# A decoder layer on one core: five engine orders and the PSUM bank table written out anew

## The chip, the cores and the metric

The kernel runs on one core of a Trainium2 chip. The metric is the device time of one execution in microseconds (us), median of the runs; before the change it is 226.62 us (226.37 to 227.07, 3 runs). The core has five engines that run their own instruction lists and meet only at semaphores: TensorE (PE, with its weight loads as PEld), VectorE (DVE), ScalarE (ACT), GpSimd (POOL) and SyncE (SP, which here issues nearly all DMAs). TensorE writes its products into PSUM, which the kernel uses as 8 banks.

## The reference, cut to what matters

x is 16 tiles of 128 positions by 128 features. Every tile goes through the same chain (LN is layer norm, RMS a norm by root mean square times a weight):

```
x1 = x + scan(sigmoid(g)*tanh(v), decay sigmoid(d))      # g, v, d = linear(RMS(x)); scan along positions
x2 = x1 + causal attention, 16 heads of width 8          # qkv = linear(RMS(x1))
y1 = LN(x + x2 + Wout(silu(gate) * up))                  # gate, up = linear(RMS(x2)), width 512
y2 = LN(y1 + softmax(y1 Wq (ctx Wk)^T / sqrt(128) + mask) (ctx Wv + bv))
out = LN(y2 + sum over the 2 best of 8 experts of p_e * (y2 Wi_e) Wo_e)
```

## The kernel before, in words

One tile's work is cut into some 150 small functions (`gru_tanh(k)`, `scores(k, n)`, `ffn_down(k)`, ...), each an engine's instructions for tile k with the waits in front and one semaphore count behind. Nothing loops at run time: on each engine the calls stand in one long list written out by hand, and an engine does them strictly in that order. Tiles overlap because the lists mix calls of many tiles; tile 0 ends about when tile 9 begins its attention. Buffers are doubled (index k % 2) or in a ring of three (k % 3), and PSUM banks come from a table `HOME`, a digit string for each kind of fill; `bank_free` makes PE wait until the bank's last reader (table `READER`) is done.

The part the argument turns on is the score product. fp32 queries and keys are split into three bf16 parts each: `qk_high` and `qk_middle` on ACT (L1679, L1684), `qk_rest_of` on DVE (L2367) and `qk_low` on POOL (L531). `parts_save(k)` on SP stores the parts to a DRAM scratch (L325, L327), and `parts_stack(k)` loads them back as rows of `q_stack` and `k_stack` with six DMAs of 96 KB (L343, L344). Then PE makes four groups `scores(k, 0..3)` (L898, L900), DVE takes row maxima (`maxima`, L2373), POOL splits those into three bf16 parts (`max_split`, L512 to L518), PE turns them (`max_turn`, L908), ACT copies them (`max_copy`, L1702), and `max_stack(k)` on SP puts them into the stack (L351). Only then come `scores_turned(k, 0..3)` (L920), exponentials on ACT (L1707), the causal cut on POOL (`keep_causal`, L524) and `att_values` (L931). A stack of tile k can only be written when `scores_turned(k-3, 3)` has read the old one.

SP also issues every input load (L276), and `store(k)` (L355), which waits for tile k's result. All of them share SP's one list and one DMA queue. Other names: `power` (L464) is a POOL power for a norm's inverse root, `xat_residual` L507, `gru_decay` L494, `moe_add` L536 and L539, `xat_copy_probs` L1763 and `xat_values` L1029 (context attention), `moe_scale` L1786, `layernorm_apply` L2345.

Of the kernel before, what the change touches and what calls it, by code (L numbers as in the profile page):

```python
# [30 lines left out]
    "w_gru": "2",  # L31
    "gru_turn": "7455706504066707",
    "gru_gates": "7431366450220243",
    "ctx_turn": "6627551266212665",
    "gru_turn_back": "1360443042236564",
    "w_qkv": "7",
    "w_kq": "6",
    "w_ox": "4",
    "qkv_turn": "1477471341642702",
    "qk_project": "0475522332560402",  # L40
    "ctx_project": "5202401366532130",
    "v_project": "1510703113465040",
    "w_ei": "3",
    "w_ej": "6",
    "w_up": "4",
    "w_m0": "1",
    "w_gate": "2",
    "scores": "7375127346416464464006263177462347453702725737411561374136154741",
    "w_out": "1",
    "w_m1": "3",  # L50
    "max_turn": "0733676753272014",
    "probs": "1253375302654215141224305043056252132667606715514420064630475353",
    "att_values": "7115176432677644",
    "att_back": "2165553615073161",
    "att_turn": "7556512500323114",
    "att_project": "2150451511303176",
    "ffn_turn": "2311103401270355",
    "ffn_gate": "3135771537616652",
    "ffn_up": "2751004754337761",
    "ffn_down": "0456041034420435",  # L60
    "xat_turn": "4766266562723700",
    "xat_scores": "2701531432023504",
    "xat_turn_probs": "6211666161324675",
    "xat_values": "6764657031222315",
    "moe_turn": "7031353722563024",
    "moe_logits": "1046370767550127",
    "moe_experts_0": "4765762352145340",
    "moe_experts_1": "6230412652727353",
}
WEIGHTS = ("w_gru", "w_qkv", "w_kq", "w_ox", "w_ei", "w_ej", "w_up", "w_m0", "w_gate", "w_out", "w_m1")  # L70
# [63 lines left out]
def decoder_layer(nc, x, ctx, mask, w_mix, Wg, bg, Wv, bv, Wd, bd, w_attn, Wqkv, Wo, w_ffn, Wgate, Wup,  # L134
# [4 lines left out]
    with ExitStack() as stack:  # L139
# [111 lines left out]
        def after(eng, name, n):  # L251

            if n > 0:
                eng.wait_ge(S[name], n)

        def after_all(eng, *waits):

            for name, n in waits:
                after(eng, name, n)

# [12 lines left out]
        def _(sp):  # L273
# [17 lines left out]
            load_x(0)  # L291
            load(raw[:, R_GRU, :], Wg, "w_in_a")
            load(raw[:, R_GRU + 2, :], Wd, "w_in_a")
            for n, v in enumerate((bg, bv, bd)):
                load_column(3 + n, v, "w_col_a")
            load_column(1, w_attn, "w_col_q")
            load_x(1)
            load_ctx(0)
            load(raw_xk[:], xWk, "w_in_x")
            load(raw_xq[:], xWq, "w_in_x")  # L300
            load(raw[:, R_XWV, :], xWv, "w_in_o")
            load(raw[:, R_WO, :], Wo, "w_in_o")
            load_x(2)
            load_column(2, w_ffn, "w_col_f")
            load(raw[:, R_GATE:R_GATE + FF, :], Wgate.rearrange("(n p) k -> p n k", p=P), "w_in_g")
            load(raw[:, R_UP:R_UP + FF, :], Wup.rearrange("(n p) k -> p n k", p=P), "w_in_u")
            load(raw[:, R_WI:R_WI + EXPERTS, :], Wi.rearrange("e d h -> d e h"), "w_in_e")
            load(wmo_sb[:], Wmo.rearrange("e h d -> h e d"), "w_in_m")
# [47 lines left out]

            load_ctx(1)
# [6 lines left out]
            parts_save(2)  # L364
            max_stack(0)
# [4 lines left out]
            parts_save(4)  # L370
            max_stack(2)
# [3 lines left out]
            load_small()  # L375
            max_stack(3)
            parts_stack(5)
            load_x(3)
# [5 lines left out]
            parts_stack(7)  # L384
            max_stack(6)
            parts_save(8)
            parts_stack(8)
            max_stack(7)
            max_stack(8)
            parts_save(9)  # L390
            parts_stack(9)
            parts_save(10)
            max_stack(9)
            parts_stack(10)
            store(0)
            parts_save(11)
            store(1)
            store(2)
            parts_stack(11)
            parts_save(12)  # L400
            max_stack(10)
            parts_stack(12)
            parts_save(13)
            store(3)
            max_stack(11)
            parts_stack(13)
            parts_save(14)
# [22 lines left out]
        def _(pool):  # L430
# [30 lines left out]
            def power(src, dst, ready, k, rsd, used):  # L461

                after_all(pool, (ready, k + 1), (used, k - 1))
                nc.gpsimd.tensor_tensor(dst, src, neghalf[:], ALU.pow).then_inc(S[rsd], 1)  # L464

            def gru_power(k):
                b = k % 2
                power(ss[:, 0, b:b + 1], rs[:, 0, b:b + 1], "gru_ss", k, "gru_rs", "gru_xn")

            def qkv_power(k):  # L470
                b = k % 2
                power(ss[:, 1, b:b + 1], rs[:, 1, b:b + 1], "qkv_ss", k, "qkv_rs", "qkv_xn")

            def ffn_power(k):
                b = k % 2
                power(ss[:, 2, b:b + 1], rs[:, 2, b:b + 1], "ffn_ss", k, "ffn_rs", "ffn_xn")

            def ffn_ln_power(k):
                b = k % 2
                power(mv[:, 0, b, 1:2], lrs[:, 0, b:b + 1], "ffn_mv", k, "ffn_rs1", "ffn_y1")  # L480

            def xat_ln_power(k):
                b = k % 2
                power(mv[:, 1, b, 1:2], lrs[:, 1, b:b + 1], "xat_mv", k, "xat_rs", "xat_y2")

            def moe_ln_power(k):
                b = k % 2
                power(mv[:, 2, b, 1:2], lrs[:, 2, b:b + 1], "moe_mv", k, "moe_rs", "moe_out")

            def gru_decay(k):  # L490
                b = k % 2
                after_all(pool, ("gru_tanh", k + 1))

                nc.gpsimd.tensor_scalar(gru_a[:, b, :], gru_t[:, b, 2, :], 0.499, 0.5, ALU.mult, ALU.add).then_inc(S["gru_decay"], 1)  # L494

            def ffn_residual(k):
                b = k % 2
                after(pool, "att_x2", k + 1)
                after(pool, "ffn_z", k - 1)
# [9 lines left out]
            def max_split(k):  # L509
                b = k % 2  # L510
                after_all(pool, ("max_max", 4 * (k + 1)))
# [21 lines left out]
            def moe_add(k):  # L533
# [4 lines left out]
                after(pool, "moe_high", k - 1)  # L538
                nc.gpsimd.tensor_tensor(first_half[:, b, :], term_pairs[:, b, 0, :], term_pairs[:, b, 1, :], ALU.add).then_inc(S["moe_first"], 1)  # L539

            row_patterns()
            gru_power(0)
# [7 lines left out]
            gru_decay(2)  # L550
            gru_power(5)
            qk_low(0)
            qkv_power(1)
            qkv_power(2)
            gru_decay(3)
            gru_power(6)
            qk_low(1)
            causal_tiles()
            gru_power(7)
            gru_decay(4)  # L560
            qkv_power(3)
            gru_power(8)
            qk_low(2)
            gru_decay(5)
# [3 lines left out]
            gru_decay(6)  # L568
            qk_low(3)
            max_split(1)  # L570
            keep_causal(0, 0)
            keep_causal(0, 1)
# [6 lines left out]
            gru_decay(7)  # L579
            ffn_residual(0)  # L580
            qk_low(5)
            max_split(3)
            keep_causal(2, 0)
# [3 lines left out]
            gru_decay(8)  # L587
            gru_power(9)
            qk_low(6)
            qkv_power(7)  # L590
            ffn_residual(1)
            max_split(4)
            xat_residual(0)
            xat_ln_power(0)
            ffn_power(2)
            keep_causal(3, 0)
            gru_power(10)
            keep_causal(3, 1)
            ffn_ln_power(1)
            max_split(5)  # L600
            moe_add(0)
            qkv_power(8)
            qk_low(7)
            xat_residual(1)
            ffn_residual(2)
            keep_causal(4, 0)
            keep_causal(4, 1)
            xat_ln_power(1)
            ffn_power(3)
            ffn_residual(3)  # L610
            ffn_ln_power(2)
            xat_residual(2)
            max_split(6)
            gru_power(11)
            gru_power(12)
            keep_causal(5, 0)
            moe_ln_power(0)
            qk_low(8)
            keep_causal(5, 1)
            xat_ln_power(2)  # L620
            moe_add(1)
            ffn_power(4)
            ffn_ln_power(3)
            xat_residual(3)
            gru_decay(9)
            max_split(7)
            keep_causal(6, 0)
            ffn_residual(4)
            keep_causal(6, 1)
            gru_decay(10)  # L630
            moe_add(2)
            ffn_power(5)
            ffn_ln_power(4)
            qkv_power(9)
            xat_residual(4)
            ffn_residual(5)
            max_split(8)
            gru_power(13)
            xat_ln_power(3)
            gru_power(14)  # L640
            ffn_residual(6)
            ffn_power(6)
            qk_low(9)
            xat_ln_power(4)
            ffn_ln_power(5)
            keep_causal(7, 0)
            moe_ln_power(1)
            keep_causal(7, 1)
            gru_decay(11)
            moe_add(3)  # L650
            xat_residual(5)
            ffn_ln_power(6)
            qkv_power(10)
# [2402 lines left out]
```

## Time and profile before

| | before |
|---|---|
| median of 3 runs | 226.62 us |
| lowest, highest | 226.37, 227.07 us |
| span of the profiled execution | 224.5 us |
| mean granted TensorE clock | 0.994 |
| DMA, HBM traffic | 20.05 MB moved, 86 GB/s to and from HBM over the span |

The profiled execution's own time is its span of 224.5 us from the first to the last instruction; the median of the runs shown lies 2.1 us above it. A row of the timeline has the start in us, the duration, the engine, the line and operation, the tiles written and read, a count where neighbours are merged, and in brackets how long the engine stood idle before it and what ended that. PE rows are pipelined: neighbouring rows overlap, and the distance of their starts is what counts. The chain of waits is followed back from the last instruction; its rows are a start, a length and who had the time.

### The profile page before, as it was taken

How to read it: one execution, taken by the hardware profiler on the slowest of the kernel's cores; microseconds unless marked ns; L12 is line 12 of the kernel's file. 1: busy time of each engine (PE TensorE's matmuls, PEld its weight loads, DVE VectorE, ACT ScalarE, POOL GpSimd, SP SyncE). 2: the span in 40 equal slices, each digit the busy share in tenths (PEclk: the TensorE clock that was granted, in tenths of full speed). 3: DMA queues.
4: the chain of work that ended last, by engine and by line, in shares of the span. 5: the costliest groups of instructions: out<-in, count | busy, mean ns of one | idle time of the engine just before them, and what ended most of it. 6: DMA issues, size and time to landing. Idle time of an engine off the chain costs nothing.

```text
span 224.5 us, 6962 instructions
## 1 busy us (share of the span) xinstructions
PE 207.8 (93%) x2170; PEld 173.5 (77%) x2170; DVE 183.7 (82%) x667; ACT 172.1 (77%) x663; POOL 140.3 (62%) x302
## 2 busy tenths in 40 slices
PE   7889999999999999999999999999989999998840
PEld 3568988999988799799778988798786899884310
DVE  3573775579879789988998999989988897999984
ACT  4799988987798796889699889986668867646730
POOL 5464535637568775777468766975648847547452
PEclk9999999999999999999999999999999999999997
DMA  4988745555742324002400555445460000000001
GB/s 99 252 256 191 181 110 134 149 149 137 172 107 52 105 55 108 0 7 49 108 1 4 123 140 127 109 116 102 127 154 13 5 25 15 16 0 1 12 23 35
DMA packets 33716, 20.05 MB, mean 89 GB/s; under 512 B 20497, under 2 KB 31249, under 8 KB 33681
## 3 DMA queue, kind: packets, MB, share of 16 engines
q1 hardware_dynamic: 32992, 19.35, 34.2%
q8 instruction: 18, 0.29, 0.6%
q10 hardware_dynamic: 688, 0.26, 0.4%
q14 instruction: 18, 0.14, 0.3%
HBM read 14.16 MB, written 5.24 MB: 86 GB/s over the span
## 4 chain that ended last, share of the span: by engine, by line
PE 49%; DVE 14%; DMA 9%; SPq 8%; issue 7%; ACT 7%; POOL 5%; POOLq 0%; DVEq 0%; ACTq 0%
PE ps L966 8%; DMA k_stack<-qk_scratch 5%; PE ps L931 5%; PE ps L843 4%; PE ps L1048 4%; SPq L276 4%; PE ps L898 4%; PE ps L920 4%; PE ps L989 4%; DMA ctx_sb<-in_ctx_dram 3%; PE ps L900 2%; PE ps L877 2%; PE ps L857 2%; DVE acc L2488 2%; ACT probs L1707 2%
## 5 line engine op out<-in xcount | busy, mean ns | idle before, releaser
L2373 DVE TENSOR_REDUCE neg_max<-ps 128x4 f32<-128x512 f32 x64 | 43.1, 677 | 4.7 <-PE ps L900 4.4
L1707 ACT ACTIVATE probs<-ps 128x512 f32<-128x512 f32 x64 | 38.4, 606 | 4.8 <-PE ps L920 4.5
L464 POOL TENSOR_TENSOR lrs<-mv,neghalf 128x1 f32<-128x1 f32 x48 | 26.5, 553 | 24.0 <-DVE mv L2418 8.4
L464 POOL TENSOR_TENSOR rs<-ss,neghalf 128x1 f32<-128x1 f32 x48 | 27.1, 567 | 20.7 <-ACT junk L1626 20.5
L966 PE MATMUL ps<-xT,guT 128*128 128x128 f32 x256 | 34.0, 276 | 0.0
L1048 PE MATMUL ps<-w_moe,y2T 128*128 128x512 f32 x64 | 32.6, 599 | 0.4 <-ACT terms L1786 0.4
L966 PEld LDWEIGHTS ps<-xT,guT 128*128 128x128 f32 x256 | 31.2, 192 | 0.3
L524 POOL TENSOR_SCALAR_AFFINE_SELECT probs<-probs 128x600 f32<-128x600 f32 x32 | 24.2, 758 | 8.1 <-ACT probs L1707 7.8
L898 PE MATMUL ps<-k_stack,q_stack 125*128 125x128 bf16 x256 | 24.9, 219 | 1.3 <-DMA k_stack<-qk_scratch 1.3
L920 PE MATMUL ps<-q_stack,k_stack 128*128 128x128 bf16 x256 | 24.8, 219 | 0.0
L920 PEld LDWEIGHTS ps<-q_stack,k_stack 128*128 128x128 bf16 x256 | 18.8, 99 | 3.8 <-issue 2.3
L1786 ACT ACTIVATE terms<-ps,moe_c 128x128 f32<-128x128 f32 x64 | 18.2, 371 | 4.2 <-DVE moe_c L2483 4.0
L1631 ACT ACTIVATE xn<-x_all,rs 128x128 f32<-128x128 f32 x48 | 19.6, 413 | 2.2 <-POOL rs L464 1.9
L898 PEld LDWEIGHTS ps<-k_stack,q_stack 125*128 125x128 bf16 x256 | 18.1, 98 | 2.9 <-DMA k_stack<-qk_scratch 1.8
L900 PE MATMUL ps<-above,identb 128*128 128x296 bf16 x64 | 18.7, 292 | 0.0
L931 PE MATMUL ps<-probs,values 128*32 128x128 f32 x512 | 17.3, 276 | 0.1
L989 PE MATMUL ps<-outT,hidden 128*128 128x128 f32 x128 | 17.1, 277 | 0.1
L989 PEld LDWEIGHTS ps<-outT,hidden 128*128 128x128 f32 x128 | 15.8, 191 | 1.4 <-DVE hidden L2402 0.8
L1626 ACT ACTIVATE junk<-x_all 128x129 f32<-128x129 f32 x48 | 15.2, 320 | 1.9 <-DVE x_all L2361 0.7
L531 POOL TENSOR_TENSOR qk_parts<-qk_rest,qk_parts 128x256 bf16<-128x256 f32 x16 | 11.0, 687 | 7.4 <-ACT qk_parts L1684 7.3
L931 PEld LDWEIGHTS ps<-probs,values 128*32 128x32 f32 x512 | 13.1, 109 | 3.1 <-issue 1.5
L536 POOL TENSOR_TENSOR term_pairs<-terms 128x256 f32<-128x256 f32 x16 | 11.6, 727 | 4.7 <-ACT terms L1786 4.6
(156 smaller groups left out, 584.9 us busy)
## 6 DMA issues: line engine op xcount, KB each, us to landing
q_stack<-qk_scratch SPq DMA_DIRECT2D x48, 96.0 KB
k_stack<-qk_scratch SPq DMA_DIRECT2D x48, 96.0 KB
qk_scratch<-qk_parts SPq DMA_DIRECT2D x16, 192.0 KB, 2.2
ctx_sb<-in_ctx_dram SPq DMA_DIRECT2D x4, 256.0 KB, 3.5
qk_scratch<-qk_parts SPq DMA_DIRECT2D x16, 64.0 KB, 2.4
out_dram<-x_all SPq DMA_DIRECT2D x16, 64.0 KB, 1.6
x_all<-in_x_dram SPq DMA_DIRECT2D x2, 256.0 KB, 3.1
raw<-in_L_ffn_Wi_dram SPq DMA_DIRECT2D x1, 512.0 KB, 6.0
```

The costliest lines, as they stand in the source:

```text
L464: nc.gpsimd.tensor_tensor(dst, src, neghalf[:], ALU.pow).then_inc(S[rsd], 1)
L524: nc.gpsimd.affine_select(out=later, in_=later, compare_op=ALU.is_ge, fill=0.0, base=MROWS, pattern=[[0, 2 * QUARTER], [1, P - MROWS]], ch ...
L898: nc.tensor.matmul(home[:, h, :], q_stack[0:SROWS, r, QUARTER * n + h, :], k_stack[0:SROWS, r, QUARTER * n + h, :], start=(h == 0), stop=F ...
L900: nc.tensor.matmul(home[:, :, MROWS + 1:P], identb[:], above[:, :, MROWS + 1:P], start=False, stop=True).then_inc(S["max_scores_ps"], 1)
L920: last = nc.tensor.matmul(home[:, j, :], k_stack[:, r, h, :], q_stack[:, r, h, :], start=True, stop=True)
L931: last = nc.tensor.matmul(view("att_values", k)[COLS * j:COLS * j + COLS, r, :], values[:, b, t, QUARTER * r + j, :], probs[:, b, 2 * r + ...
L966: last = nc.tensor.matmul(view(fill, k)[:, n, :], guT[:, g, n * P:(n + 1) * P], xT[:, 1, b, :], start=True, stop=True)
L989: last = nc.tensor.matmul(view("ffn_down", k)[:, 0, :], hidden[:, b, n, :], outT[:, n, :], start=(n == 0), stop=(n == FF - 1))
L1048: nc.tensor.matmul(as_one(view(fill, k)), y2T[:, b, :], w_moe[:, 4 * n:4 * n + 4, :], start=True, stop=True).then_inc(S[("moe_m0_ps", "moe ...
L1631: nc.scalar.activation(xn[:, n, b, :], src, ACT.Copy, scale=rs[:, n, b:b + 1]).then_inc(S[done], 1)
L1707: nc.scalar.activation(probs[:, b, n, :, :], view("probs", 4 * k + n), ACT.Exp, scale=HD ** -0.5).then_inc(S["att_p"], 1)
L2373: nc.vector.tensor_reduce(neg_max[:, b, QUARTER * n:QUARTER * n + QUARTER], view("scores", 4 * k + n), AX_X, ALU.max, negate=True).then_in ...
```

## The change

Every engine's list of calls is written in a new order, and `HOME` has new digits. No call is added or taken away: ACT, DVE, POOL and PE have the same calls as before (485, 510, 226 and 543), and SP's loads, which stood as plain lines at the head of its list, become functions of their own, so that each has a place in the list; `load_small`, which issued three loads, is split into `load_mask`, `load_wr` and `load_xbv`. Waits that another wait already implies are left out (PE's instructions that only wait go from 381 to 333, POOL's from 131 to 33, DVE's stay at 116, SP's at 61, ACT's go from 92 to 95).

```diff
 HOME = {
-    "gru_turn": "7455706504066707",
+    "gru_turn": "1201355622320764",
...
-            load_x(0)
-            load(raw[:, R_GRU, :], Wg, "w_in_a")
...
+            def load_wg():
+                load(raw[:, R_GRU, :], Wg, "w_in_a")
...
-            def load_small():
+            def load_mask():
                 load(mask_sb[:], mask, "w_small")
+
+            def load_wr():
                 load(wr_sb[:], Wr, "w_small")
+
+            def load_xbv():
                 load(xbv_sb[:], xbv.rearrange("(a n) -> a n", a=1).to_broadcast([P, P]), "w_small")
...
             parts_save(5)
-            load_small()
             max_stack(3)
+            load_x(3)
             parts_stack(5)
-            load_x(3)
             parts_save(6)
...
             parts_save(14)
             max_stack(12)
             parts_stack(14)
+            parts_save(15)
+            max_stack(13)
             store(4)
-            parts_save(15)
-            store(5)
-            max_stack(13)
             parts_stack(15)
             max_stack(14)
+            store(5)
             max_stack(15)
...
             def att_values(k):
                 b = k % 2
-                after(pe, "max_v", k + 1)
                 after(pe, "att_kept", 2 * (k + 1))
```

On SP, around the stack of tile 5 (`q_stack` and `k_stack` from `qk_scratch`), the list before is:

```order
L325 DMA qk_scratch<-qk_parts 128x6x128
L327 DMA qk_scratch<-qk_parts 128x2x128
L276 DMA mask_sb<-in_mask_SxS_fk_dram 128x128
L276 DMA wr_sb<-in_L_ffn_Wr_dram 128x8
L276 DMA xbv_sb<-in_L_xattn_bv_dram 128x128
L351 DMA q_stack<-nmT 3x16x128
L343 DMA q_stack<-qk_scratch 24x2048
...
L344 DMA k_stack<-qk_scratch 24x2048
L276 DMA x_all<-in_x_dram 128x6x128
```

And in the new list, the same place:

```order
L344 DMA qk_scratch<-qk_parts 128x6x128
L346 DMA qk_scratch<-qk_parts 128x2x128
L370 DMA q_stack<-nmT 3x16x128
L271 DMA x_all<-in_x_dram 128x6x128
L362 DMA q_stack<-qk_scratch 24x2048
...
L363 DMA k_stack<-qk_scratch 24x2048
```

The three small loads have moved forward, past earlier stacks, and the load of x's last six tiles (384 KB) now stands ahead of tile 5's six stack loads instead of behind them.

On POOL, where tile 12's low part is made (`qk_parts<-qk_rest,qk_parts`), the list before is:

```order
L507 TENSOR_TENSOR y1b<-y,xbv_sb 128x128
L524 AFFINE_SELECT probs<-probs 128x8x75
L531 TENSOR_TENSOR qk_parts<-qk_rest,qk_parts 128x2x128
L512 CAST nm_parts<-neg_max 128x16
L514 TENSOR_TENSOR nm_rest<-neg_max,nm_parts 128x16
L516 CAST nm_parts<-nm_rest 128x16
L518 TENSOR_TENSOR nm_parts<-nm_rest,nm_parts 128x16
L464 TENSOR_TENSOR lrs<-mv,neghalf 128x1
L494 TENSOR_SCALAR gru_a<-gru_t 128x128
L507 TENSOR_TENSOR y1b<-y,xbv_sb 128x128
```

In the new list:

```order
L551 TENSOR_TENSOR y1b<-y,xbv_sb 128x128
L556 CAST nm_parts<-neg_max 128x16
L558 TENSOR_TENSOR nm_rest<-neg_max,nm_parts 128x16
L560 CAST nm_parts<-nm_rest 128x16
L562 TENSOR_TENSOR nm_parts<-nm_rest,nm_parts 128x16
L540 TENSOR_SCALAR gru_a<-gru_t 128x128
L551 TENSOR_TENSOR y1b<-y,xbv_sb 128x128
L575 TENSOR_TENSOR qk_parts<-qk_rest,qk_parts 128x2x128
L503 TENSOR_TENSOR rs<-ss,neghalf 128x1
L503 TENSOR_TENSOR lrs<-mv,neghalf 128x1 x2
```

Tile 12's low part has moved behind the split of tile 10's maxima (four rows), tile 15's decay and tile 8's residual; on DVE `qk_rest_of(12)` likewise stands behind the last two `maxima` of tile 10, and `qk_rest_of(13)` behind three of tile 11 instead of ahead of them all.

At the end of POOL's list stand, before:

```order
L464 TENSOR_TENSOR lrs<-mv,neghalf 128x1
L536 TENSOR_TENSOR term_pairs<-terms 128x256
L539 TENSOR_TENSOR first_half<-term_pairs 128x128
L464 TENSOR_TENSOR lrs<-mv,neghalf 128x1 x3
L536 TENSOR_TENSOR term_pairs<-terms 128x256
L539 TENSOR_TENSOR first_half<-term_pairs 128x128
L464 TENSOR_TENSOR lrs<-mv,neghalf 128x1
```

and now:

```order
L503 TENSOR_TENSOR lrs<-mv,neghalf 128x1 x3
L580 TENSOR_TENSOR term_pairs<-terms 128x256
L582 TENSOR_TENSOR first_half<-term_pairs 128x128
L503 TENSOR_TENSOR lrs<-mv,neghalf 128x1
L580 TENSOR_TENSOR term_pairs<-terms 128x256
L582 TENSOR_TENSOR first_half<-term_pairs 128x128
L503 TENSOR_TENSOR lrs<-mv,neghalf 128x1 x2
```

The last tile's sum of expert terms (L536, L539) now stands ahead of tile 14's last power instead of behind it.

## Rows read from the trace of the kernel before

**Rows 1.** The page's first part: busy time by engine.
```profile
PE 207.8 (93%) x2170; PEld 173.5 (77%) x2170; DVE 183.7 (82%) x667; ACT 172.1 (77%) x663; POOL 140.3 (62%) x302
```
**Rows 2.** Busy time of each engine in stretches; the first row names the columns.
```profile
core 0: us, PE busy (x) PEld busy (x) DVE busy (x) ACT busy (x) POOL busy (x), PEclk, DMA share, GB/s
22.40:140.30 117.90, 116.83 (x1331) 103.09 (x1330) 98.69 (x332) 100.26 (x390) 76.53 (x166) 1.00 0.39 96
140.30:174.00 33.70, 32.14 (x406) 26.66 (x404) 30.30 (x106) 25.46 (x93) 23.50 (x52) 1.00 0.43 103
174.00:202.00 28.00, 27.75 (x286) 24.55 (x284) 24.80 (x101) 19.09 (x70) 17.42 (x36) 1.00 0.04 12
```
**Rows 3.** The chain of waits from 140 to 172 us: start, length, who.
```profile
145.73 3.45 DMA qk_scratch<-qk_parts
...
151.19 3.85 DMA k_stack<-qk_scratch
155.09 0.40 PE ps L898 x4
...
158.33 1.88 SPq L344
...
160.66 2.77 DMA k_stack<-qk_scratch
163.48 0.40 PE ps L898 x4
...
166.52 3.97 DMA k_stack<-qk_scratch
```
**Rows 4.** Who waited for whom, PE alone: total us, times, longest.
```profile
PE ps L898 <- DMA k_stack<-qk_scratch: 1.3, 3, 0.9
```
**Rows 5.** PE's timeline where it waits outside the stacks, and at tile 5's.
```profile
17.75 0.33 PE L843 MATMUL ps<-ident,ctx_sb 128*128 128x128 f32 x1 [0.35 <-DMA ctx_sb<-in_ctx_dram]
...
59.92 0.38 PE L898 MATMUL ps<-k_stack,q_stack 125*128 125x128 bf16 x4
...
113.55 0.49 PE L1029 MATMUL ps<-ctx_kv,xat_pT 128*128 128x128 f32 x2 [0.44 <-ACT xat_pT L1763]
...
147.68 0.39 PE L898 MATMUL ps<-k_stack,q_stack 125*128 125x128 bf16 x4
```
**Rows 6.** ACT's timeline ahead of the wait at 113.55.
```profile
111.72 1.14 ACT L1786 ACTIVATE terms<-ps,moe_c 128x128 f32<-128x128 f32 x4 [1.07 <-DVE moe_c L2483]
```
**Rows 7.** SP's timeline around tile 5's stack.
```profile
50.85 1.43 SPq L276 DMA_DIRECT2D wr_sb<-in_L_ffn_Wr_dram  x1
...
55.80 0.36 SPq L344 DMA_DIRECT2D k_stack<-qk_scratch  x1
56.21 0.41 SPq L276 DMA_DIRECT2D x_all<-in_x_dram  x1
```
**Rows 8.** DMA issues: count, KB each, us to landing.
```profile
x_all<-in_x_dram SPq DMA_DIRECT2D x1, 384.0 KB, 4.2
```
**Rows 9.** POOL's timeline around tile 12's low part.
```profile
136.50 0.67 POOL L531 TENSOR_TENSOR qk_parts<-qk_rest,qk_parts 128x256 bf16<-128x256 f32 x1
...
138.18 0.22 POOL L518 TENSOR_TENSOR nm_parts<-nm_rest,nm_parts 128x16 bf16<-128x16 f32 x1
...
140.43 0.36 POOL L494 TENSOR_SCALAR gru_a<-gru_t 128x128 f32<-128x128 f32 x1
140.87 0.45 POOL L507 TENSOR_TENSOR y1b<-y,xbv_sb 128x128 f32<-128x128 f32 x1
```
**Rows 10.** SP's timeline, the last of tile 12's stack.
```profile
142.37 0.36 SPq L344 DMA_DIRECT2D k_stack<-qk_scratch  x1
```
**Rows 11.** DVE's work by line: busy us, mean ns, idle before.
```profile
L2345 DVE TENSOR_SCALAR x_all<-z,mv,lrs 128x128 f32<-128x128 f32 x16 | 6.3, 391 | 1.1 <-POOL lrs L464 1.1
```
**Rows 12.** POOL's timeline near the end.
```profile
217.94 0.55 POOL L464 TENSOR_TENSOR lrs<-mv,neghalf 128x1 f32<-128x1 f32 x1 [0.58 <-DVE mv L2514]
218.46 0.72 POOL L536 TENSOR_TENSOR term_pairs<-terms 128x256 f32<-128x256 f32 x1
```
**Rows 13.** ACT's timeline near the end.
```profile
217.19 1.14 ACT L1786 ACTIVATE terms<-ps,moe_c 128x128 f32<-128x128 f32 x4 [0.89 <-DVE moe_c L2483]
```

More of the change, by code:

```diff
@@ L63 @@
[L63 to L68, printed above, removed]
+    "w_gru": "0",
+    "gru_turn": "1201355622320764",
+    "gru_gates": "0250405206343545",
+    "ctx_turn": "1251272725616740",
+    "w_qkv": "3",
+    "gru_turn_back": "4616202200303662",
+    "w_kq": "0",
+    "w_ox": "4",
+    "qkv_turn": "6734257026174141",
@@ new lines @@
+    "qk_project": "3736063326605144",
+    "ctx_project": "4246334034637417",
+    "w_ei": "6",
+    "w_gate": "1",
+    "w_up": "3",
+    "v_project": "6071546544105040",
+    "w_m0": "7",
+    "w_out": "1",
+    "scores": "4534013442022206311767132173347117105636613750367764136254314642",
+    "w_ej": "5",
+    "w_m1": "5",
+    "max_turn": "2573333530407126",
+    "probs": "1064630327040475513703003472250254770640474731276201155243562252",
+    "att_values": "3775473633766712",
+    "att_back": "6332765433533472",
@@ L355, in store @@
                 sp.dma_start(out[k], x_all[:, k, 0:P]).then_inc(S["stored"], 16)
+            load_x(0)
+            load_wg()
+            load_wd()
+            load_bias(0)
+            load_bias(1)
+            load_bias(2)
+            load_norm_q()
+            load_x(1)
+            load_ctx(0)
+            load_xk()
+            load_xq()
+            load_xv()
+            load_wo()
+            load_x(2)
+            load_norm_f()
+            load_gate()
+            load_up()
+            load_wi()
+            load_wm()
             load_ctx(1)
@@ L1103, in _ @@
-            scores(0, 2)
-            w_out()
-            scores(0, 3)
-            gru_gates(6)
-            ctx_turn(7)
-            w_m1()
+            gru_turn(5)
+            qkv_turn(1)
+            w_gate()
+            qk_project(1)
+            w_up()
+            gru_gates(4)
+            gru_turn(6)
+            gru_gates(5)
+            v_project(0)
+            w_m0()
+            gru_turn_back(3)
+            gru_gates(6)
+            qkv_turn(2)
+            v_project(1)
+            ctx_project(2)
@@ new lines, in _ @@
+            qk_project(2)
+            gru_turn_back(4)
+            w_out()
+            scores(0, 0)
+            ctx_project(3)
+            scores(0, 1)
+            scores(0, 2)
+            ctx_turn(4)
+            qkv_turn(3)
+            ctx_turn(5)
+            w_ej()
+            scores(0, 3)
+            qk_project(3)
+            ctx_turn(6)
+            ctx_turn(7)
+            ctx_project(4)
+            w_m1()
+            ctx_project(5)
+            max_turn(0)
+            gru_turn_back(5)
@@ L1231, in _ @@
+            scores_turned(4, 2)
+            scores_turned(4, 3)
+            att_back(3)
+            xat_values(1)
+            scores_turned(5, 0)
+            scores_turned(5, 1)
+            ffn_down(2)
+            qkv_turn(8)
+            scores_turned(5, 2)
+            gru_turn(10)
+            scores(6, 1)
+            att_turn(3)
+            att_values(4)
+            scores_turned(5, 3)
+            moe_turn(1)
+            qk_project(8)
+            xat_turn(2)
             att_project(3)
[L1232 removed]
+            moe_logits(1)
@@ L1283, in _ @@
             xat_scores(3)
-            scores(8, 1)
             ffn_down(4)
-            gru_turn_back(9)
+            ctx_turn(15)
+            att_values(6)
+            ctx_project(13)
+            gru_turn(11)
+            xat_turn_probs(3)
+            att_back(6)
             scores(8, 2)
-            v_project(7)
             moe_experts(2, 1)
-            att_values(6)
-            max_turn(7)
+            xat_values(3)
+            xat_turn(4)
+            scores(8, 3)
+            scores_turned(7, 0)
@@ L1634, in gru_squares @@
                 b = k % 2
+                after(act, "gru_rs", k - 1)
                 for n, (first, _) in enumerate(X_LOADS):
@@ L1641, in gru_normalize @@
                 b = k % 2
-                normalize(k, x_all[:, k, 0:P], 0, "gru_rs", "gru_xn")
+                after(act, "gru_rs", k + 1)
+                normalize(k, x_all[:, k, 0:P], 0, "gru_xn")
             def gru_copy(k):
@@ L1650, in gru_tanh @@
                 b = k % 2
+                after(act, "gru_decay", k - 1)
+                after(act, "gru_xs", k - 1)
                 if k == 0:
@@ L1661, in qkv_squares @@
                 b = k % 2
-                after_all(act, ("gru_x1", k + 1))
+                after(act, "gru_x1", k + 1)
                 squares(x1_all[:, k, 0:P + 1], 1, b, "qkv_ss")
@@ L1666, in qkv_normalize @@
                 b = k % 2
-                normalize(k, x1_all[:, k, 0:P], 1, "qkv_rs", "qkv_xn")
+                after(act, "qkv_rs", k + 1)
+                normalize(k, x1_all[:, k, 0:P], 1, "qkv_xn")
             def qkv_copy(k):
@@ L1683, in qk_middle @@
                 after(act, "qkv_rest", k + 1)
+                after(act, "parts_saved_%d" % b, 32 * (k // 2))
                 nc.scalar.copy(qk_parts[:, b, :, 1, :], qk_rest[:, b, :, :]).then_inc(S["qkv_mid"], 1)
@@ L1690, in v_copy @@
                     act.wait_ge(S["const_dve"], 3)
-                after(act, "att_vT_ps", k - 1)
                 for t in range(2):
@@ L1725, in ffn_normalize @@
                 b = k % 2
-                normalize(k, x1_all[:, k, 0:P], 2, "ffn_rs", "ffn_xn")
+                after(act, "ffn_rs", k + 1)
+                normalize(k, x1_all[:, k, 0:P], 2, "ffn_xn")
             def ffn_copy(k):
```

1885 lines of the change are left out of this document (917 added, 968 removed).

## The prediction

> **What bounds the kernel now.** I read the busy line of the page first, then busy time in stretches, then the chain of waits, then PE's waits, and last the timelines of the places where PE stands idle and where the lists change. The busy line shows PE at 207.8 us of 224.5 and DVE at 183.7 as the next [rows 1]. The stretches tell where the rest is. From 22.4 to 140.3 us PE is busy 116.83 of 117.90, so all waits there together are 1.07 us; from 174 to 202 it is busy 27.75 of 28.00; between them, from 140.3 to 174, it is busy 32.14 of 33.70 and idle 1.56 [rows 2]. Nothing in the change alters PE's own work, so over those 180 us it can win at most about 2.9 us of idle time, and where it doesn't meet idle time it can only lose.
>
> In the middle stretch the end is not set by PE. The chain of waits goes from the save of a tile's parts (3.45 us at 145.73) through a stack load (3.85 at 151.19) to four score matmuls, then through SP's issues, one of them 1.88 us long, and two more stack loads of 2.77 and 3.97 us [rows 3]. That is a ring of SP, one DMA queue and PE, with POOL's low parts in front of each save. Of PE's idle time 1.3 us in three waits, the longest 0.9, is for a `k_stack` [rows 4]. Elsewhere the waits are single: 0.35 us for the context tile at 17.75, 0.44 us for `xat_pT` at 113.55 [rows 5]. The first 22 us (loads, first tile) and the last 22 us (the last tile's chain across DVE, POOL and ACT) are bound by latency.
>
> **The change part by part.** The same calls remain, so the sum is made of waits only. It is made against the profiled execution's span of 224.5 us; the median lies 2.1 us above that and I keep this distance.
>
> (a) *Start.* The context turn that waits 0.35 us for its load [rows 5] stands behind another group of scores in the new list. That wait goes if the group in front is ready; but the scores need tile 0's stack, and ACT has two squares of other tiles ahead of tile 0's chain. Bounds: all of the wait gained, −0.35, to about as much lost, +0.35. I take −0.1, nearer to nothing, since the first tile is a chain of latencies.
>
> (b) *Load of x past tile 5's stack.* Before, the load's issue takes 0.41 us at 56.21, right behind the last of the six stack issues at 55.80 [rows 7], and it lands 4.2 us later [rows 8], at 60.4. PE uses the stack at 59.92 and does not wait [rows 5]. In the new list the stack is the last of the two. If the queue takes both in the same total time and the new last lands at 60.4 plus the moved issue of 0.41, PE waits 60.8 − 59.92 = 0.9 us. That is the upper bound. But the three small loads have left this place, of which the issue of `wr_sb` alone took 1.43 us [rows 7], so that x can be on its way while the stack still waits for the save of its parts. Lower bound 0; I take +0.2. The Trainium skill's page "DMA: Bandwidth & Descriptors", section "Two DMAs through the same engine are not ordered", says that descriptors of one queue on one DMA engine start in order but are pipelined. By that rule the stack's packets stand behind all 384 KB of x and this term would be its upper bound, +0.9, and the whole sum 0.0 in place of −0.7; no row of before shows that order of the two, the moved small loads speak against the full price, and I give it room as rival D below.
>
> (c) *ACT ahead of the context values.* PE's 0.44 us at 113.55 ends with ACT's copy of `xat_pT` [rows 5]. In front of that copy ACT does four expert scalings that had waited 1.07 us for `moe_c` [rows 6]. In the new list the copy stands ahead of them, so what it waited for is no longer in its way, and 1.07 is more than 0.44: −0.4 (bounds −0.44 and 0). Late next there are the scalings, for which the expert matmuls have other PE work between.
>
> (d) *The middle stretch.* Four edits act on one ring.
> First, tile 12's low part (0.67 us at 136.50) moves behind the split of tile 10's maxima (ends 138.18 + 0.22 = 138.40), a decay of 0.36 and a residual of 0.45 [rows 9]. If none of these waits, it starts (138.40 − 137.17) + 0.36 + 0.45 = 2.0 us later. If decay and residual can only run when they ran before, it starts at 140.87 + 0.45 = 141.3, 4.8 us later. Queued behind it are the save of tile 12, its six stack loads, and in the same queue the save of tile 13. The last stack load of tile 12 was issued at 142.37 [rows 10]; with 2.77 to 3.97 us to landing, as for the stacks in the chain [rows 3], it was there at 145.1 to 146.3, and PE used it at 147.68 [rows 5]: a margin of 1.4 to 2.5 us. So a delay of 2.0 costs 0 to 0.6, one of 4.8 costs 2.3 to 3.4. For the likeliest I take the small delay, as POOL has free time (23.50 busy of 33.7 in the next stretch [rows 2]), at +0.5.
> Second, tile 13's low part comes a little sooner for tile 13's own wait: −0.2 (bounds −0.4 and +0.4, one row of 0.36 or 0.45 either way).
> Third, on SP tile 15's save goes ahead of two stores, and on PE a group of turned scores of tile 12 now runs ahead of tile 14's first scores, which fills part of what PE waits for: −0.5, out of the longest single wait, 0.9 [rows 4] (bounds −0.9 and 0).
> Fourth, the 1.88-us issue at 158.33 is on the chain; its like take 0.36 [rows 10], so 1.5 us are in excess. If it was an accident of one moment, that comes back in part: −0.5 (bounds −1.5 and 0; it overlaps the waits of the third edit).
> Net of (d): +0.5 − 0.2 − 0.5 − 0.5 = −0.7.
>
> (e) *DVE in 174 to 202.* Four small calls of the experts' routing and norm have moved behind tile 15's last maxima. The largest of them, the norm's application, takes 0.39 us [rows 11], so the four are at most 1.6 us, and DVE has 28.00 − 24.80 = 3.2 us free there [rows 2]. That cover hides most of it: +0.2; if it is gone, +1.6.
>
> (f) *End.* The last tile's sum of terms, at 218.46, stood behind tile 14's last power, 0.55 us at 217.94 [rows 12], and now stands ahead of it. But ACT makes those terms only by 217.19 + 1.14 = 218.33 [rows 13], so the sum can start 218.46 − 218.33 = 0.13 us sooner: −0.1 (bounds −0.13 and 0). The rest of that chain is the same.
>
> (g) *Banks and left-out waits.* With the new bank digits a fill can wait for another reader than before. PE's whole idle time from 22.4 to 140.3 us is 1.07 [rows 2], so there is little to gain, and a new wait would be of the size of the single ones, 0.44 [rows 5]. Waits that are left out were on sequencers that kept PE busy 99% there, so they give nothing that shows. 0, bounds −0.3 and +0.5.
>
> Sum: −0.1 + 0.2 − 0.4 − 0.7 + 0.2 − 0.1 + 0 = −0.9, and as (d)'s third and fourth share one wait I give 0.2 back: −0.7. Span 223.8, median 223.8 + 2.1 = 225.9 us.
>
> **Rivals.**
> *B, the stacks are no longer waited for.* All 1.3 us of waits [rows 4] go and so do the single ones: −1.3 − 0.1 − 0.4 − 0.1 + 0.4 for (b) and (e) = −1.5, 225.1 us. For it: the long issue is alone in that stretch, and PE gets other work ahead of the stack of tile 14. Against it: save, landing and load remain 3 to 4 us each [rows 3], and tile 12 begins later.
> *C, slower: tile 12's late part.* Its delay passes the margin of 2.5 us at the latest, PE waits at `scores(12, 0)` or `scores(13, 0)`, and as every later stack waits for the one three tiles ahead and shares one queue, nothing of it is given back: the middle of 0.6 and 3.4 is 2.0, and (d)'s gains of 1.2 are lost, with the other terms at −0.2: +1.8, 228.4 us. For it: decay and residual ran at 140.43 and 140.87 before, and they now stand in front. Against it: in front of POOL's new order the same work may be ready sooner.
> *D, x eats the gain.* (b) at its upper bound and one bank wait of 0.44 [rows 5] make −0.7 + 0.7 + 0.4 = +0.4: 227.0 us, no change that can be told.
>
> **How the numbers follow.** A measurement here can tell about 0.3%, 0.68 us, so faster means under 225.94. Forecast 0.45, with a range of its own of 225.3 to 226.5, of which half is faster and half the same (0.23 and 0.22); B 0.20, faster; C 0.25, slower; D 0.10, the same. Faster 0.43, same 0.32, slower 0.25. For 8 in 10 the range has to reach B and some of its overshoot (224.4) and the middle of C (228.4).
>
> **What would show it.** (a) No wait for the context turn near 18 us. (b) A wait of `scores(5, 0)` for `k_stack` near 60 us: none or a few tenths if right, near 0.9 by D. (c) `xat_values(5)` without its 0.44. (d) The waits for `k_stack` on PE fewer or shorter than 1.3 us in all, none at tile 12, and PE's idle time from about 140 to 174 at 0.9 instead of 1.56; by C a wait of 1 us or more at tile 12 or 13. All of SP's issues in that stretch under 1 us if the long one was an accident. (e) PE as busy as before after 174 us. (f) The same length from PE's last matmul to the end. The forecast is wrong if PE's idle time in the middle stretch is over 2 us, or if a wait appears before 140 us at a place that had none.

## The result, and the profile after

The changed kernel takes 232.38 us (median of 4 runs, 231.87 to 233.20) against 226.50 us (4 runs): ratio 1.026, 95% interval 1.023 to 1.028. It is 5.9 us slower; the forecast was 225.9, and the upper end of the range 228.4. The profiled execution, which is the slowest of the four (233.20), has a span of 231.5 us against 224.5 before.

The page's busy line, and TensorE's granted clock in 40 slices of 5.8 us (9 is 90% of full speed or more):

```profile
PE 215.2 (93%) x2170; PEld 177.3 (77%) x2170; DVE 181.4 (78%) x667; ACT 171.8 (74%) x663; POOL 141.0 (61%) x302
```
```profile
PEclk9999999999999999999999999999999999996776
```

PE has the same 2170 matmuls and is busy 7.4 us longer; the 64 expert matmuls alone take 37.2 us against 32.6 (the page's row of L1087, L1048 before). The last four slices show where the clock is below full speed. In the stretches of [rows 2] little has changed (PE busy 116.51 of 117.90 us up to 140.3, against 116.83); it even has no idle time left from 174 to 202 us:

```profile
140.30:174.00 33.70, 32.08 (x373) 26.32 (x372) 28.78 (x102) 24.68 (x91) 21.38 (x48) 1.00 0.43 109
174.00:202.00 28.00, 28.00 (x310) 24.36 (x308) 24.07 (x96) 18.54 (x67) 18.50 (x38) 1.00 0.05 12
```

The end in steps of 2 us (columns as in [rows 2]; behind the length stand PE's busy time and, third from the right, its clock):

```profile
206.00:208.00 2.00, 1.97 (x9) 1.13 (x8) 1.90 (x11) 1.57 (x7) 1.41 (x4) 1.00 0.14 40
208.00:210.00 2.00, 0.60 (x4) 0.33 (x3) 2.00 (x11) 0.88 (x4) 1.92 (x4) 1.00 0.01 1
210.00:212.00 2.00, 1.60 (x6) 0.99 (x6) 1.84 (x9) 0.69 (x3) 1.13 (x3) 0.66 0.02 4
212.00:214.00 2.00, 2.00 (x5) 0.96 (x5) 1.30 (x10) 0.56 (x3) 0.00 (x0) 0.50 0.11 33
214.00:216.00 2.00, 2.00 (x6) 1.31 (x6) 1.31 (x8) 1.49 (x7) 0.47 (x1) 0.50 0.00 0
...
222.00:224.00 2.00, 2.00 (x4) 0.92 (x3) 0.23 (x1) 1.14 (x4) 0.70 (x2) 0.50 0.00 0
```

And the same end in the kernel before:

```profile
206.00:208.00 2.00, 1.64 (x7) 0.66 (x5) 2.00 (x11) 0.63 (x4) 1.92 (x5) 1.00 0.02 4
208.00:210.00 2.00, 1.83 (x9) 1.08 (x8) 1.76 (x14) 1.32 (x8) 0.11 (x1) 1.00 0.00 0
210.00:212.00 2.00, 1.57 (x4) 0.49 (x3) 1.78 (x13) 1.37 (x6) 1.30 (x3) 1.00 0.11 33
```

Before, PE has small pauses all along, but always some work between them, and the clock stays at 1.00 until PE is done (its last matmul ends at 217.00). After, PE runs almost without a pause until 208 us, is busy 0.60 of the next 2 us, and then the clock is at 0.50 (1.2 GHz) from 212 to beyond 216, and again at 222. PE's timeline shows what that does to the expert matmuls (L1087, two to a call):

```profile
208.56 0.46 PE L1058 MATMUL ps<-ctx_kv,y1T 128*128 128x128 f32 x2 [0.45 <-ACT y1T L1795]
209.97 0.33 PE L886 MATMUL ps<-ident,y 128*128 128x128 f32 x1 [0.95 <-DVE y L2387]
...
211.91 2.07 PE L1087 MATMUL ps<-w_moe,y2T 128*128 128x512 f32 x2
...
219.59 0.33 PE L886 MATMUL ps<-ident,y 128*128 128x128 f32 x1 [1.68 <-DVE y L2387]
220.28 0.39 PE L1079 MATMUL ps<-wr_sb,y2T 128*128 128x8 f32 x2 [0.35 <-ACT y2T L1811]
220.53 4.52 PE L1087 MATMUL ps<-w_moe,y2T 128*128 128x512 f32 x6
```

And before:

```profile
205.72 1.02 PE L1048 MATMUL ps<-w_moe,y2T 128*128 128x512 f32 x2
...
214.11 0.33 PE L843 MATMUL ps<-ident,y 128*128 128x128 f32 x1 [0.98 <-DVE y L2345]
...
215.04 1.96 PE L1048 MATMUL ps<-w_moe,y2T 128*128 128x512 f32 x4
```

Two of them take 2.07 us at 211.91; before, two took 1.02 (at 205.72) and the last four 1.96 (at 215.04). The row at 219.59 is `moe_turn(15)`, which ran at 214.11 before. It waits for tile 15's norm on DVE, which in DVE's list stands behind tile 13's sum, and that sum waited for expert matmuls at the low clock. Behind `moe_turn(15)` stand six expert matmuls where there were four, and the call in their middle, `moe_experts(14, 1)`, is awaited by DVE, whose list is in order, so that tile 15's sum waits behind tile 14's. The chain of waits:

```profile
214.84 3.09 PE ps L1087 x4
217.96 1.14 DVE acc L2532 x4
219.19 0.36 DVE y L2387
...
220.67 3.31 PE ps L1087 x4
224.00 1.13 DVE acc L2532 x4
...
226.35 0.55 POOL lrs L503
```

The sum of tile 14 begins at 224.00, when tile 14's second expert call is done; tile 15's follows only after it, at 226.41. All of the loss is there by PE's last matmul, which ends at 225.05, 8.0 us later than before; from it to the end of the span it is 6.4 us against 7.5.

### The profile page after: what moved, and what is told of

The parts are those of the page before. It is cut to its first block, busy times and chain, and to the rows that moved or that the text cites. A ratio compares the mean times of both kernels' runs of the same rounds, so it can differ in the third digit from the quotient of the medians.

```text
span 231.5 us, 6819 instructions
## 1 busy us (share of the span) xinstructions
PE 215.2 (93%) x2170; PEld 177.3 (77%) x2170; DVE 181.4 (78%) x667; ACT 171.8 (74%) x663; POOL 141.0 (61%) x302
## 4 chain that ended last, share of the span: by engine, by line
PE 68%; DMA 11%; SPq 6%; DVE 6%; issue 4%; ACT 2%; POOL 2%; POOLq 0%; DVEq 0%; ACTq 0%
PE ps L1087 11%; PE ps L1008 10%; DMA k_stack<-qk_scratch 7%; PE ps L973 6%; PE ps L886 6%; PE ps L1030 6%; PE ps L941 5%; PE ps L963 4%; DMA qk_scratch<-qk_parts 4%; PE ps L943 3%; SPq L362 2%; PE ps L823 2%; PE ps L1069 2%; SPq L363 2%; PE ps L900 2%
## 5 line engine op out<-in xcount | busy, mean ns | idle before, releaser
L2415 DVE TENSOR_REDUCE neg_max<-ps 128x4 f32<-128x512 f32 x64 | 42.6, 682 | 8.7 <-PE ps L943 8.5
L1749 ACT ACTIVATE probs<-ps 128x512 f32<-128x512 f32 x64 | 37.1, 603 | 4.1 <-PE ps L963 4.0
L1087 PE MATMUL ps<-w_moe,y2T 128*128 128x512 f32 x64 | 37.2, 676 | 0.0
L941 PEld LDWEIGHTS ps<-k_stack,q_stack 125*128 125x128 bf16 x256 | 18.6, 98 | 5.7 <-DMA k_stack<-qk_scratch 3.8
L963 PE MATMUL ps<-q_stack,k_stack 128*128 128x128 bf16 x256 | 22.6, 219 | 0.0
L963 PEld LDWEIGHTS ps<-q_stack,k_stack 128*128 128x128 bf16 x256 | 18.1, 98 | 4.8 <-issue 2.7
```

Source lines behind the costliest of these rows:

```text
L941: nc.tensor.matmul(home[:, h, :], q_stack[0:SROWS, r, QUARTER * n + h, :], k_stack[0:SROWS, r, QUARTER * n + h, :], start=(h == 0), stop=F ...
L963: last = nc.tensor.matmul(home[:, j, :], k_stack[:, r, h, :], q_stack[:, r, h, :], start=True, stop=True)
L1087: nc.tensor.matmul(as_one(view(fill, k)), y2T[:, b, :], w_moe[:, 4 * n:4 * n + 4, :], start=True, stop=True).then_inc(S[("moe_m0_ps", "moe ...
L1749: nc.scalar.activation(probs[:, b, n, :, :], view("probs", 4 * k + n), ACT.Exp, scale=HD ** -0.5).then_inc(S["att_p"], 1)
L2415: nc.vector.tensor_reduce(neg_max[:, b, QUARTER * n:QUARTER * n + QUARTER], view("scores", 4 * k + n), AX_X, ALU.max, negate=True).then_in ...
```

## The experiments

Twelve kernels ran; each ratio, with its 95% interval, is to the kernel before on the same chip. Theory 1 is the clock, theory 2 the order of the end as such, theory 3 that everything is lost ahead of 200 us.

**The two ends exchanged.** The lists were cut at the same calls (PE behind `ffn_down(14)`, about 196 us), and the rest put into the other kernel's order. Of the changed kernel with the end of before:

> The changed kernel with the calls behind ffn_down(14) on PE, ffn_silu(15) on DVE, moe_copy(11) on ACT and ffn_ln_power(13) on POOL put back into the order of before, the banks of these PE fills taken from before, and nine waits that the other version leaves out written in again. Theory 1 and 2: the end is as short as before, only what was lost ahead of 200 us stays: before + 2 to 2.5 us, 228.5 to 229. Theory 3: 232 as the changed kernel.

Measured: 228.83 against 226.50, ratio 1.010 (1.007 to 1.013). Of the kernel before with the changed kernel's end:

> The kernel before with only the calls behind the same four cuts put into the order of the changed kernel, banks as before. Theory 1 and 2: the end is as long as in the changed kernel, before + 4 to 5 us, 230.5 to 231.5; by theory 1 with a clock of 0.50 in part of the last 20 us. Theory 3: 226.5, as before.

Measured: 230.20 against 226.50, 1.016 (1.013 to 1.020), a little under the 230.5 to 231.5 expected, with PE busy 0.82 us from 206 to 208 and the clock at 0.55 in the mean of 210 to 212 us:

```profile
208.00:210.00 2.00, 1.34 (x6) 0.86 (x7) 1.91 (x10) 0.83 (x5) 0.97 (x2) 1.00 0.01 4
210.00:212.00 2.00, 2.00 (x7) 1.39 (x6) 1.55 (x10) 1.09 (x7) 0.00 (x0) 0.55 0.11 33
```

So the end costs 3.7 us and what lies ahead of it 2.3, together 6.0 where 5.9 were measured; by the intervals each of the two is known to some 0.8 us. Theory 3 falls.

**PE's end alone.**

> The kernel before with only PE's calls behind ffn_down(14) put into the order of the changed kernel; DVE, ACT and POOL keep theirs. If PE's list alone opens the idle stretch (expert matmuls done early, little left to fill): before + 3 to 5 us, 229.5 to 231.5, with the clock at 0.50 for several us near 210. If the order of DVE and ACT is what makes PE wait: within 1 us of before, 226 to 227.5, clock 1.00.

Measured: 233.83, 1.030 (1.025 to 1.034), outside what either reading expected: PE's list alone costs more (7.3 us) than with the lists of DVE, ACT and POOL that belong to it. It is enough to open the gap and to lower the clock, but it also sets lists against each other that don't fit, so it prices nothing.

**The gap filled.** Extra matmuls whose result nobody reads, in the changed kernel:

```diff
+            warm_into("xat_scores", 15, 2)
             xat_scores(15)
+            warm_into("moe_turn", 13, 5)
             moe_turn(13)
...
+            warm_into("moe_turn", 15, 5)
             moe_turn(15)
```

> The changed kernel with 14 extra bf16 matmuls (128x512, operands that are there from the start, each into the bank of the fill that comes next) put into PE's list where its last 25 us stand idle: 2 ahead of xat_scores(15), 5 ahead of moe_turn(13), 2 ahead of moe_logits(13), 5 ahead of moe_turn(15). Theory 1 (the idle stretch of PE from 208 to 210 us makes the granted clock fall from 1.00 to 0.50, and the slow clock is what stretches the end): the clock stays at 1.00 to the last expert matmul, these take 1.0 us a pair and not 2.07, and the time falls by 3.5 to 5 us, to 227.5 to 229. Theory 2 (the end is longer because tile 15's context attention comes 2.6 us later behind the expert matmuls, the clock is a side effect): the time falls by 1 us at most, to 231 or more. Theory 3 (all is lost in the stacks before 200 us): no change, 232.

Measured: 232.28, 1.023 (1.019 to 1.026): no gain, so as it stands theory 2's number. The profile says that the test was spoilt. The clock held where the fill worked, and fell behind a new pause, which the fill itself made by waiting for its bank's reader. The six executions bear it out: the two with a mean clock of 0.993 and 0.995 took 230.70 and 230.49 us, the four at 0.976 to 0.984 took 231.94 to 233.95. In the profiled one (0.976):

```profile
216.34 2.32 PE L825 MATMUL ps<-warm 128*128 128x512 bf16 x5 [2.37 <-ACT terms L1840]
...
219.67 4.56 PE L1094 MATMUL ps<-w_moe,y2T 128*128 128x512 f32 x6
```
```profile
214.00:216.00 2.00, 0.00 (x0) 0.00 (x0) 1.90 (x11) 0.85 (x4) 1.39 (x4) 1.00 0.00 0
216.00:218.00 2.00, 1.66 (x4) 0.59 (x5) 1.39 (x6) 0.29 (x2) 1.25 (x3) 0.59 0.10 31
```

So it was done again, into a bank that nothing else uses in that stretch:

> The changed kernel with 19 extra bf16 matmuls (128x512) in PE's last 25 us, this time all into bank 3, which no fill of the last 25 us uses, so that they wait for nobody: 2 ahead of xat_scores(15), 5 ahead of moe_turn(13), 1 ahead of moe_logits(13), 10 ahead of moe_turn(15), 1 ahead of moe_logits(15). In the run before, the five for moe_turn(15) waited 2.4 us for the reader of their bank and the clock fell there. Theory 1 (the fall of the clock to 0.50 stretches the end): the clock stays at 1.00 to the last expert matmul, the last six take 2.8 to 3.0 us instead of 4.5, moe_turn(15) starts near 217 instead of 219.6, and the time is 229.5 to 230.5, 2 to 3 us under the changed kernel. Theory 2 (order alone): 231.5 to 232.5, whatever the clock does.

Measured: 230.31, 1.016 (1.012 to 1.020), as theory 1 expected, about 2.1 us under the changed kernel. The clock is 1.00 in every stretch until PE is done, `moe_turn(15)` starts at 217.37, and the last six take 2.82 us:

```profile
214.44 2.32 PE L824 MATMUL ps<-warm 128*128 128x512 bf16 x10
217.37 0.33 PE L892 MATMUL ps<-ident,y 128*128 128x128 f32 x1 [0.61 <-DVE y L2398]
...
218.30 2.82 PE L1093 MATMUL ps<-w_moe,y2T 128*128 128x512 f32 x6
```
```profile
218.00:220.00 2.00, 1.95 (x6) 1.09 (x7) 1.33 (x10) 0.56 (x4) 1.92 (x4) 1.00 0.11 33
```

So there are 19 matmuls more, and the kernel is faster.

**The opposite: less work.** In the kernel before, four expert calls are each replaced by a shorter matmul:

```diff
+                if (k, n) in ((11, 1), (12, 0), (12, 1), (13, 0)):
+                    nc.tensor.matmul(as_one(view(fill, k)), warm[:, 0:P], warm[:], start=True, stop=True).then_inc(done, 1)
+                    return
...
```

> The kernel before with less work on PE: the expert matmuls (11,1), (12,0), (12,1) and (13,0) are each replaced by one bf16 matmul of the same shape on other operands, 0.2 us in place of 0.86 (the experts' share of these tiles is left out). It has 2.6 us less to do on PE between 202 and 208 us, so PE stands idle there. Theory 1: the granted clock falls to 0.50 a little later, and the kernel is slower for having less work, 227.5 to 229.5. Theory 2 (idle time is harmless): 225.5 to 226.5, clock 1.00 to the end of PE.

Measured: 227.99 against 226.42, 1.006 (1.003 to 1.009): slower by 1.6 us for 2.6 us less work, as theory 1 expected. The clock falls behind two stretches with little work, and is at 0.50 from 210 to 214 us:

```profile
204.00:206.00 2.00, 0.61 (x3) 0.21 (x2) 1.90 (x11) 1.88 (x9) 1.86 (x4) 1.00 0.00 0
206.00:208.00 2.00, 1.30 (x7) 0.72 (x7) 2.00 (x11) 0.41 (x2) 1.92 (x4) 1.00 0.01 4
208.00:210.00 2.00, 1.70 (x6) 0.76 (x6) 1.80 (x11) 1.23 (x7) 0.97 (x3) 0.58 0.00 0
```

**The other part of the end: one call.**

```diff
+            moe_experts(14, 1)
             moe_turn(15)
             moe_logits(15)
             moe_experts(15, 0)
-            moe_experts(14, 1)
             moe_experts(15, 1)
```

The call's bank in `HOME` changes with it.

> The changed kernel with one call moved: moe_experts(14,1), two matmuls, goes ahead of moe_turn(15), where PE waits 1.7 us, instead of standing between the two expert calls of tile 15; its bank is 3 in place of 5, since moe_turn(15) uses 5. If the last six matmuls in a row are part of the price (1.0 us more at full clock, up to 1.7 us at half, ahead of the last sum): 230.5 to 231.5. If the start of moe_turn(15) alone decides: 232 to 232.5.

Measured: 230.49, 1.017 (1.013 to 1.021), 1.9 us under the changed kernel. Its clock fell too, but for a shorter time, and not a second time before PE was done, so this gain is in part the clock's; four matmuls are left behind `moe_logits(15)`, at full clock:

```profile
212.00:214.00 2.00, 2.00 (x7) 1.48 (x6) 1.47 (x10) 1.04 (x7) 0.00 (x0) 0.50 0.11 33
214.00:216.00 2.00, 2.00 (x4) 0.75 (x3) 1.82 (x11) 0.74 (x4) 1.18 (x2) 0.65 0.00 0
216.00:218.00 2.00, 1.26 (x3) 0.20 (x2) 1.70 (x8) 1.14 (x4) 1.07 (x2) 1.00 0.00 0
```

```profile
219.01 1.96 PE L1087 MATMUL ps<-w_moe,y2T 128*128 128x512 f32 x4
```

Both edits together:

> The changed kernel with both edits that brought it about 2 us each: moe_experts(14,1) ahead of moe_turn(15) (into bank 4), and 14 extra bf16 matmuls into bank 6 (2 ahead of xat_scores(15), 5 ahead of moe_turn(13), 1 ahead of moe_logits(13), 5 ahead of moe_turn(15), 1 ahead of moe_logits(15)). If both edits work by the same thing, the granted clock in the last 20 us: their gains do not add, 229.7 to 230.5. If the six expert matmuls at the end have a price of their own (two of them, 0.9 us at full clock, now stand in the gap): 229.0 to 229.7. If they add in full: 228.5. The rest over before, 226.5, is then the order ahead of 200 us (1.2 us by the start of ffn_down(14)) and the rest of the end's order.

Measured: 228.74 against 226.79, 1.009 (1.006 to 1.013): 3.6 us under the changed kernel. The clock is again 1.00 until PE is done, so the step from the filled kernel to this one (230.31 to 228.74) prices the call with the clock held: some 1.5 us, though the two intervals just overlap.

```profile
216.00:218.00 2.00, 1.17 (x7) 0.36 (x5) 1.89 (x9) 1.14 (x4) 1.06 (x2) 1.00 0.00 0
```

The end's 3.7 us are accounted for within the noise, 2.1 for the clock and some 1.5 for the call. What is left over before, 2.0 us, agrees with what the exchange of the ends left.

**What is lost ahead of the end.** First SP's list alone:

> The kernel before with only SP's list taken from the changed kernel: the small loads earlier, x's last load ahead of tile 5's stack, tile 15's save ahead of the two stores. By the steps (b) and (d) of the prediction: -0.3 us, 226.0 to 226.7. If what the changed kernel loses ahead of 200 us (2.2 us by the two runs that exchange the ends) comes from the transfers in the shared queue: 228 to 229. If it comes from the orders of PE and of the compute engines: 226 to 227.

Measured: 228.37, 1.010 (1.007 to 1.013). The number is the one expected if the shared queue were the cause, but its trace tells of something else. One wait is new:

```profile
PE ps L965 <- DMA q_stack<-nmT: 1.5, 1, 1.5
PE ps L943 <- DMA k_stack<-qk_scratch: 1.3, 3, 0.7
```

The new list has `parts_save(8)` ahead of `max_stack(6)`. With the other engines of before, tile 8's parts are not there in time, the maxima of tile 6 queue behind them (issued at 82.51 instead of 79.46), and PE waits 1.54 us at `scores_turned(6, 0)`. The changed kernel, whose other lists are made for it, has no such wait. The wait for the context tile has grown too, from 0.4 to 0.9 us; that too is gone in the changed kernel. The waits for `k_stack` in this run are as before, 1.3 us [rows 4], and `scores(5, 0)` does not wait. So the run shows no price of (b) and no gain of SP's part of (d), and does not find the 2.2 us. Then the new order up to 145 us, and from there that of before:

> The changed kernel's orders and banks for all calls that it has done by 145 us, and from there the order and banks of before on every engine (SP too); nine waits that the changed kernel leaves out are written in again. The two runs that exchange the ends leave 2.2 us that the changed kernel loses elsewhere. If it loses them ahead of 145 us: 228.3 to 229. If they arise in the stacks of tiles 13 to 15 behind 145 us: 226.5 to 227. By the profiles so far (PE stands 0.5 to 0.75 us behind at 140 us, mean of three against three): 227 to 227.5.

Measured: 230.71, 1.020 (1.016 to 1.024): more than any reading expected, and inconclusive. The seam made a wait of 2.8 us of its own, of PE for a bank that DVE still read:

```profile
PE ps L889 <- DVE acc L2541: 2.8, 1, 2.8
```

This part stays open. `ffn_down(14)` starts at 196.0, 195.5, 197.5 and 196.8 us in four profiled kernels with the front of before, and at 198.4, 196.4, 197.2, 198.1, 198.2 and 198.5 in six with the new front: means 196.4 and 197.8. So some 1.3 us seem to be lost by then, but the two groups overlap, and no single wait was found that explains it. Where the other 1.0 is was not found either.

**A version that beats both.** If idle time is filled where PE waits, in the kernel before:

```diff
-            scores(14, 0)
             xat_values(9)
             scores_turned(12, 3)
+            ffn_down(10)
+            scores(14, 0)
             scores(14, 1)
-            ffn_down(10)
```

and so at six other places:

> The kernel before with seven places of PE's list changed, each by one to three calls that stood right behind a waiting call and now stand ahead of it (ahead of ctx_turn(4), xat_values(5), xat_turn(7), gru_turn_back(15), scores(13,0), scores(14,0) and scores(15,0); other banks than the waiting call's). In the trace of before PE waits 0.3 to 1.0 us at each, 3.8 us together. If idle time of PE sets the end up to 174 us: 1.5 to 2.5 us faster, 224 to 225. If the ring of parts, saves and stacks sets it (a stack is awaited the longer, the sooner PE comes): no change, 226 to 227. If calls put ahead are themselves late, or what waits for the postponed call becomes late: 227 to 228.5.

Measured: 225.31 against 226.79, 0.994 (0.991 to 0.996), 1.5 us faster, the least that was expected if PE's idle time sets the end. The waits for `k_stack` are gone from its list, and PE's idle time from 140.3 to 174 us is 0.43 us against 1.56 [rows 2]:

```profile
140.30:174.00 33.70, 33.27 (x420) 27.72 (x418) 30.51 (x107) 26.39 (x96) 24.52 (x53) 1.00 0.42 104
```

> The kernel before with only three of the seven places of the run that filled PE's gaps: one, three and two calls ahead of scores(13,0), scores(14,0) and scores(15,0). With all seven it was 1.5 us faster. If the stacks' waits were the part that counts (1.75 us of the 3.8): 225.5 to 226. If the four other places gave it: 226.4 to 226.8, since what PE gains at a stack it then waits for elsewhere.

Measured: 225.80 against 226.43, 0.999 (0.997 to 1.001). The medians differ by 0.6 us, as expected if the stacks counted, but the interval holds no change: the three stacks alone are not shown to gain, all seven places are. PE's idle time from 140.3 to 174 us fell to 0.37 us here too, while from 174 to 202 it rose from 0.25 to 0.44, so part of what was gained at the stacks was lost again behind them.

## Why the prediction was wrong

The step that failed first is (f), with its sentence "The rest of that chain is the same", and behind it two claims at the start: that the last 22 us "are bound by latency", and that "Nothing in the change alters PE's own work". PE's own order behind 200 us had no term at all, and PE's busy time, taken as fixed, rose by 7.4 us. The runs put 3.7 us there: 2.1 for the clock and some 1.5 for `moe_experts(14, 1)`. The stretch that (f) did price, from PE's last matmul to the end, became 1.0 us shorter, where 0.1 was forecast. The prediction counted idle time of PE as something that is worth what it lasts. At the end it is worth more, since PE's speed afterwards hangs on it. The trace of before held the clue, a clock of 1.00 to PE's last matmul, with PE busy 1.57 to 1.83 of every 2 us from 206 to 212, but I took the mean clock of 0.994 for a constant.

A second step failed, and its cause stays open: the terms (a) to (d) with (g), the front. They were forecast at −0.8 together. The new front with the old end took 228.83 us, 2.3 over before, which is above the range's upper end of 228.4, though its interval (228.0 to 229.5) reaches into it. So the range may not have held even with the front's error alone. The prediction's own sign for the middle did not warn of it: PE's idle time from 140.3 to 174 us was 1.62 us, not over 2, but not the 0.9 of the forecast either.

- (a) The wait for the context tile at 17.75 is gone; one of 0.25 us on DVE at 17.17 has come. As forecast, near nothing.
- (b) Upper bound not reached: x was issued at 52.16, 1.2 us ahead of the first of the stack's issues at 53.35, since the small loads had left; `scores(5, 0)` ran at 60.07 without a wait. The rule of the Trainium skill's page "DMA: Bandwidth & Descriptors", section "Two DMAs through the same engine are not ordered", made +0.9 here, and the trace shows no wait. That does not speak against the order of starts, only against the price I put on it.
- (c) Right: the 0.44 us at 113.55 [rows 5] has no successor at `xat_values(5)`.
- (d) The delay of tile 12's low part was 3.15 us, between the bounds of 2.0 and 4.8, and made no wait: `scores(12, 0)` ran at 149.86, 2.2 us later than before, and PE had other work until then. That is rival C's place, so C was not what made it slower. The gain did not come either. No issue of SP in that stretch is over 0.8 us any more, but the waits for `k_stack` rose from 1.3 to 2.5 us in four. The longest is tile 14's, whose last load was issued at 160.57 and took 4.91 us, against 2.77 to 3.97 [rows 3]:

```profile
160.57 4.91 DMA k_stack<-qk_scratch
```

In the same 5 us the queue had tile 15's save, issued right behind, and an instruction queue moved one packet; whether either made the load late was not tried.

- (e) Right by its sign: PE is busy 28.00 of 28.00 us there, so DVE's later calls made no wait of PE.
- (g) The bank waits stayed small; the only one with a name is 0.18 us of `moe_turn(7)` for DVE's maxima at 144.15.

## What to carry to other kernels

Where the granted clock is 1.00 to the end, ask what keeps it there before any work is moved out of the last stretch: a call that fills a small pause late can be worth more than the pause (2.6 us of work left out made this kernel 1.6 us slower). A plan that runs the filling work early can look better until the filling is used up: here PE was busy 28.00 of 28.00 us from 174 to 202, and 0.60 of 2.00 from 208 to 210. So compare two orders by what is left for the last 20 us as well. When a part of one kernel's lists is put into another, read the new trace for a wait at the seam before the number is believed: two of the twelve runs here had one of 1.5 us or more.

## What the runs showed of the hardware that was not expected

The clock fell although no single wait of PE in the 10 us ahead was longer than 0.95 us (after), or 1.06 us in the run with less work; before, one of 0.98 us (ahead of 214.11) was not followed by a fall while PE had work. Ahead of the fall after, PE had stood idle 0.45, 0.95 and 0.36 us within 2.6 us, with one or two short matmuls between. The Trainium skill's page "TensorE: Matmul & The Clock Gate", section "A second HAM failure mode: psum-queue depth-cycling", tells of a kernel whose frequent small pauses between groups of matmuls made the clock swing between its two levels; these traces agree (0.60 of 2 us busy, then 0.50).

After the fall PE's clock was at 0.50 for more than 6 us although PE was busy throughout (from 211 to beyond 217 us), and a later pause of 1.68 us was followed by a second fall. Matmuls that nobody reads held it at 1.00 as well as real ones: 19 of them, in a kernel that became 2.1 us faster for it.
